# A deformable-sampling stage: offsets of all tiles ahead of the value blocks, and ScalarE as the only copier of the blocks

## The diff under test

TensorE makes the offsets of all eight tiles first, then the value blocks of all eight. ScalarE copies the eight offset tiles, takes the sigmoid, copies both halves of the value blocks of tiles 0 to 5, makes the hat functions, and copies tiles 6 and 7. VectorE copies no value blocks. The semaphore `p_vcp` now counts two copies per tile, and `p_vcv` is gone.

```diff
@@ -64,6 +64,7 @@
 VBANKS = 5
 HIDS, HBANKS = 8, 3
 RINGS = 4
+EARLY_TILES = 6
 F16_ROOM = 2.0 ** 14
 X_SCALE = 2.0 ** 10
 SHIFTS = (0, 1, WW, WW + 1)
@@ -288,7 +289,7 @@
         p_d, p_dcp, p_v, p_vcp, p_sig, p_frac, p_abs, p_hat, p_done = (
             sem("p_d"), sem("p_dcp"), sem("p_v"), sem("p_vcp"), sem("p_sig"), sem("p_frac"), sem("p_abs"),
             sem("p_hat"), sem("p_done"))
-        p_low, p_vcv = sem("p_low"), sem("p_vcv")
+        p_low = sem("p_low")
         p_tab = [sem(f"p_tab{n}") for n in range(VT)]
         p_pad = sem("p_pad")
         g_blocks, g_again = [sem(f"g_blocks{n}") for n in range(2 * GA)], sem("g_again")
@@ -380,8 +381,7 @@
 
             def table_rows(b, parity):
                 for i in range(T):
-                    sp.wait_ge(p_vcp, T * b + i + 1)
-                    sp.wait_ge(p_vcv, T * b + i + 1)
+                    sp.wait_ge(p_vcp, 2 * (T * b + i + 1))
                     rows = slice(PAD + i * P, PAD + (i + 1) * P)
                     sp.dma_start(tables[parity][rows], vt[i % VT].rearrange("p g q c -> p (g q c)")).then_inc(p_tab[i % VT], 16)
 
@@ -649,17 +649,16 @@
                     if not (isinstance(b, int) and b == 0 and i < 2):
                         pe.wait_ge(p_dcp, T * b + i - 1)
                     sampled(P_MISC[i % 2][:, 0:D_COLS], XS16, i * P, V_COLS, G_COL).then_inc(p_d, 1)
+                for i in range(T):
                     if not (isinstance(b, int) and b == 0 and i < 2):
-                        pe.wait_ge(p_vcp, T * b + i - 1)
-                        pe.wait_ge(p_vcv, T * b + i - 1)
+                        pe.wait_ge(p_vcp, 2 * (T * b + i - 1))
                     for half in range(2):
                         for q in range(2):
                             mm = sampled(bank(2 * (i % 2) + half)[:, q * G * GC:(q + 1) * G * GC],
                                          XS16, i * P + SHIFTS[2 * half + q], 0, V_COLS)
                         mm.then_inc(p_v, 1)
                 pe.wait_ge(p_dcp, T * (b + 1))
-                pe.wait_ge(p_vcp, T * (b + 1))
-                pe.wait_ge(p_vcv, T * (b + 1))
+                pe.wait_ge(p_vcp, 2 * T * (b + 1))
 
             def cover(b):
 
@@ -914,15 +913,20 @@
                     act.wait_ge(p_d, T * b + i + 1)
                     nc.scalar.activation(D[:, i, :], P_MISC[i % 2][:, 0:D_COLS], ACT.Identity,
                                          scale=scaling[:, 3, 1:2]).then_inc(p_dcp, 1)
-                    if i >= VT or not isinstance(b, int):
-                        act.wait_ge(p_tab[i % VT], 16 * (T // VT * b + i // VT))
-                    act.wait_ge(p_v, 2 * (T * b + i) + 1)
-                    nc.scalar.activation(vt[i % VT][:, :, 0:2, :].rearrange("p g q c -> p q g c"),
-                                         bank(2 * (i % 2), 2 * G * GC).rearrange("p (q g c) -> p q g c", q=2, g=G),
-                                         ACT.Copy, scale=1.0 / X_SCALE).then_inc(p_vcp, 1)
                 act.wait_ge(p_dcp, T * (b + 1))
                 nc.scalar.activation(sg, D[:, :, OFF_SC:OFF_WT], ACT.Sigmoid).then_inc(p_sig, 1)
 
+                def table_tiles(tiles):
+                    for i in tiles:
+                        if i >= VT or not isinstance(b, int):
+                            act.wait_ge(p_tab[i % VT], 16 * (T // VT * b + i // VT))
+                        for half in range(2):
+                            act.wait_ge(p_v, 2 * (T * b + i) + half + 1)
+                            nc.scalar.activation(vt[i % VT][:, :, 2 * half:2 * half + 2, :].rearrange("p g q c -> p q g c"),
+                                                 bank(2 * (i % 2) + half, 2 * G * GC).rearrange("p (q g c) -> p q g c", q=2, g=G),
+                                                 ACT.Copy, scale=1.0 / X_SCALE).then_inc(p_vcp, 1)
+
+                table_tiles(range(EARLY_TILES))
                 act.wait_ge(p_frac, b + 1)
                 nc.scalar.activation(hat0, x0, ACT.Abs).then_inc(p_abs, 1)
                 act.wait_ge(p_abs, 2 * b + 1)
@@ -930,6 +934,7 @@
                 nc.scalar.activation(hat1, x0, ACT.Abs, bias=consts[:, 1:2]).then_inc(p_abs, 1)
                 act.wait_ge(p_abs, 2 * b + 2)
                 nc.scalar.activation(hat1, hat1, ACT.Relu, scale=-1.0, bias=1.0).then_inc(p_hat, 1)
+                table_tiles(range(EARLY_TILES, T))
                 wait_alone(act, p_tab[0], 16 * (T // VT) * (b + 1))
 
             def pick_tables(b):
@@ -1248,14 +1253,6 @@
                     low = XS16[C:, half * 512:(half + 1) * 512]
                     V.scalar_tensor_tensor(out=low, in0=P_MISC[half][C:], scalar=X_SCALE, in1=low,
                                            op0=ALU.mult, op1=ALU.subtract).then_inc(p_low, 1)
-
-                for i in range(T):
-                    if i >= VT or not isinstance(b, int):
-                        wait_alone(dve, p_tab[i % VT], 16 * (T // VT * b + i // VT))
-                    dve.wait_ge(p_v, 2 * (T * b + i) + 2)
-                    V.tensor_scalar_mul(vt[i % VT][:, :, 2:4, :].rearrange("p g q c -> p q g c"),
-                                        bank(2 * (i % 2) + 1, 2 * G * GC).rearrange("p (q g c) -> p q g c", q=2, g=G),
-                                        1.0 / X_SCALE).then_inc(p_vcv, 1)
 
                 dve.wait_ge(p_sig, b + 1)
                 xy = D[:, :, OFF_XY:OFF_SC].rearrange("p t (s l) -> p t s l", l=2)
```

## The computation

```python
v = (x @ v_w + v_b).reshape(b_, h_, w_, G, C)                  # G = 8 groups, C = 32 channels
deform = (x @ qd_w + qd_b).reshape(b_, h_, w_, G, K, 2)        # K = 9 taps
scale = (x @ qs_w).reshape(b_, h_, w_, G, K, 1) + dscale
deform = (deform + prior) * jax.nn.sigmoid(scale) * MAX_SCALE
weights = (x @ qw_w + qw_b).reshape(b_, h_, w_, G, K)
px, py = ww + deform[..., 0], hh + deform[..., 1]
x0, y0 = jnp.floor(px), jnp.floor(py)
# samp: the four neighbours of (px, py) in v, bilinear, zero outside the image
out = jnp.einsum('bhwgkc,bhwgk->bhwgc', samp, weights)
x = x + out.reshape(b_, h_, w_, G * C) @ out_w + out_b
```

## Where the time went without the edit

| | before |
|---|---|
| time, median of 3 (lowest to highest) | 2890.22 us (2888.91 to 2895.27) |
| profiled execution: time, span | 2893.1 us, 2891.3 us |
| busy: PE, DVE, ACT, POOL | 73%, 68%, 849 us, 48% |
| mean granted TensorE clock | 0.868 |
| chain that ended last: PE, DVE, issue, POOLq, POOL, ACT | 33%, 30%, 20%, 6%, 5%, 3% |

### One profiled run, no edit

One profiled execution on the slowest core, in us unless ns is written; L12 is line 12 of the kernel. 1 busy time (PEld: TensorE's weight loads), 2 busy tenths in 40 slices (PEclk: granted clock), 3 DMA queues, 4 the chain that ended last, 5 costly groups with the idle time before them and its releaser, 6 DMA issues.

```text
span 2891.3 us, 60053 instructions
## 1 busy us (share of the span) xinstructions
PE 2105.1 (73%) x16418; PEld 1524.3 (53%) x16418; DVE 1959.8 (68%) x3387; ACT 848.8 (29%) x1308; POOL 1402.0 (48%) x1322
## 2 busy tenths in 40 slices
PE   3755597356858885888588858885888598858857
PEld 2433243255546654665466546564656466646745
DVE  6999705644577767766776687668766876687635
ACT  1333103200423332334233323432333143323122
POOL 0000003056655665666566656664666566645563
PEclk9877798667989997999799979997999798979968
DMA  5100110122232223222222232223222322232211
GB/s 115 44 29 29 34 73 4 73 53 55 58 100 58 62 58 100 64 62 58 97 64 60 60 98 61 61 63 96 58 63 72 92 56 61 58 100 51 61 49 26
DMA packets 148272, 183.23 MB, mean 63 GB/s; under 512 B 46573, under 2 KB 116635, under 8 KB 145677
## 3 DMA queue, kind: packets, MB, share of 16 engines
q0 software_dynamic: 42176, 85.49, 12.4%
q1 hardware_dynamic: 96320, 88.68, 9.5%
q10 hardware_dynamic: 9278, 3.84, 0.7%
HBM read 141.97 MB, written 35.92 MB: 62 GB/s over the span
## 4 chain that ended last, share of the span: by engine, by line
PE 33%; DVE 30%; issue 20%; POOLq 6%; POOL 5%; ACT 3%; DMA 2%; DVEq 2%; ACTq 0%; SPq 0%
PE psum L714 6%; PE psum L610 6%; POOL arena L463 5%; PE psum L727 4%; PE psum L594 4%; DVE arena L1416 4%; PE psum L556 4%; PE psum L581 3%; POOLq L476 2%; DVE arena L1387 2%; POOLq L487 2%; PE psum L619 2%; PE psum L697 1%; PE psum L582 1%; DVE arena L1340 1%
## 5 line engine op out<-in xcount | busy, mean ns | idle before, releaser
L463 POOL DMA_INDIRECT arena<-corner_table,arena x1299 | 1378.8, 1061 | 968.3 <-issue 951.6
L714 PE MATMUL psum<-ident,arena 128*128 128x128 f32 x4608 | 638.0, 297 | 228.3 <-DVE arena L1416 217.9
L1416 DVE TENSOR_TENSOR arena<-arena 128x1152 f32<-128x1152 f32 x480 | 624.3, 1354 | 151.3 <-POOLq L448 119.7
L714 PEld LDWEIGHTS psum<-ident,arena 128*128 128x128 f32 x4608 | 570.1, 155 | 283.0 <-issue 280.7
L956 ACT ACTIVATE arena<-psum 128x512 f32<-128x512 f32 x128 | 76.5, 598 | 995.7 <-PE psum L714 995.7
L900 ACT ACTIVATE arena<-psum,biasT,w1scale 128x512 f32<-128x512 f32 x512 | 355.0, 783 | 45.6 <-PE psum L594 44.8
L727 PE MATMUL psum<-arena 128*128 128x128 f16 x4608 | 276.1, 224 | 13.8 <-issue 12.5
L727 PEld LDWEIGHTS psum<-arena 128*128 128x128 f16 x4608 | 273.3, 101 | 16.6 <-issue 16.0
L610 PE MATMUL psum<-arena,w 128*64 128x512 f32 x1024 | 247.9, 605 | 0.0
L432 POOL MEMSET arena<- 128x17280 f32 x1 | 14.5, 14502 | 476.9 <-DVE scaling L1471 476.9
L594 PE MATMUL psum<-XT,w_high 128*128 128x512 f16 x512 | 200.7, 392 | 27.2 <-DVE X L1395 11.9
(11 more groups left out here) (237 smaller groups left out, 2702.6 us busy)
## 6 DMA issues: line engine op xcount, KB each, us to landing
corner_table<-arena SPq DMA_DIRECT2D x64, 512.0 KB
arena<-corner_table SPq DMA_DIRECT2D x512, 64.0 KB
arena<-corner_table,arena POOLq DMA_INDIRECT x1299, 2.7
arena<-c_dft SPq DMA_DIRECT2D x16, 1024.0 KB, 4.8
arena<-L_ffn_W ACTq DMA_DIRECT2D x4, 512.0 KB
out_dram<-X SPq DMA_DIRECT2D x8, 256.0 KB, 3.7
w<-L_ffn_W ACTq DMA_DIRECT2D x2, 512.0 KB
arena<-c_taps SPq DMA_DIRECT2D x1, 392.0 KB
```

Of the source, the lines that this page charges most:

```text
L463: pool.indirect_dma_start(out=ring[:, slot, k, :], out_offset=None, in_=table_rows_of[parity], in_offset=bass.IndirectOffsetOnAxis(ap=ista ...
L714: mm = nc.tensor.matmul(P_TA[g // 4][:, g % 4 * P:(g % 4 + 1) * P], prod[:, slot, k, :], ident[:, :], start=(k == 0), stop=(k == K - 1), i ...
L1416: V.tensor_tensor(prod[:, slot].rearrange("p k (q c) -> p (k q) c", q=4), ring[:, place].rearrange("p k (q c) -> p (k q) c", q=4), weights ...
```

## Expected

One sampling-stage chain was taken to set the pace: TensorE's offsets and value blocks, ScalarE's sigmoid, VectorE's coordinate steps. Starting these 9.2 us earlier in 8 images gives 74 us, less about 5: 2821 us, range 2806 to 2856.

## Measured

The kernel now needs 2.7% less time.

| | before | after |
|---|---|---|
| time, median of 4 beside each other | 2890.94 us | 2812.68 us (2811.58 to 2814.29) |
| profiled execution: time, span | 2893.1, 2891.3 us | 2812.0, 2810.2 us |
| busy: PE, DVE, ACT, POOL (us) | 2105.1, 1959.8, 848.8, 1402.0 | 2130.0, 1915.8, 877.5, 1420.5 |
| mean granted TensorE clock | 0.868 | 0.884 |

The ratio is 0.9728 (95% interval 0.9711 to 0.9745): 78 us less. The rows shown ahead of the prediction are of the eighth and last image's stage; the texts there call it the seventh. Here is the chain of waits in the same stage of the kernel after (start, length, what). It answers to the earlier trace rows: L917 is the sigmoid, with its table load just before it, L1259 VectorE's first coordinate step and L1321 the step that asks for `hat0`.

What follows compares the result with a forecast made beforehand.

Steps and rivals of the forecast that it cites:

- 8 images times 9.2 us (74 us): Sampling stage: sigmoid waits for offsets alone, so VectorE's coordinate steps start at about 2532.7 instead of 2541.86, in each image.
- about 5 for the first image and late blocks: Deduction of about 5 us from the 74 us gain, for first-image differences and late value blocks.
- The net of 69 us: Whole-kernel gain forecast: 74 us from the earlier coordinate starts over 8 images, less about 5 us.
- 5.5: Stage start: after the first offset product (2525.09), seven more tiles of 0.72 us end at 2530.1; last copy takes 0.50 us.
- the low clock throughout: TensorE at the stage's start: each offset tile costs three products of 0.24 us, 0.72 us.
- taking VectorE's copies away shortens next to nothing by itself: Sampling stage: VectorE's value-block copies wait for TensorE (1.45 us idle before one), so removing them alone shortens nothing.
- the moved work stays hidden: ScalarE's twelve copies end about 2541, hat0 is ready by 2544, stores end near 2552, picks use TensorE's idle 2550 to 2560.
- The rival: Behind the stage: later stores and picks or GpSimd's gathers hold the interpolation, 9 us return as wait; about 2892 us; 0.06 slower, 0.06 within 0.2%.

## Review

### Why the prediction was right, and where its terms were off

Forecast: 2821 us, from the sigmoid no longer waiting for the value blocks, 8 images times 9.2 us (74 us) less about 5 for the first image and late blocks. Measured: 2812.68 us, 78 us less than before.

- **The main cause is the earlier start of VectorE's serial coordinate run, which begins 2.03 us behind the last offset copy instead of behind ScalarE's last block copy.** Counted from ScalarE's first token copy, it began at 17.8 to 20.2 us before and at 10.0 to 10.7 us after, 69.4 us less over eight images, of 81.1 us between the two traces; its length stayed (261.9 and 262.4 us in sum). With the sigmoid moved back behind the block copies (and the last four copies moved ahead of the hats) the kernel took 2903.79 us: the runs began 88.9 us later in sum and the time grew by 91.1 us.
- **The net of 69 us met the measured 69.4 by luck: both of its terms were off, by about as much.** The 9.2 us per image came from the last image, whose run had begun at 20.1 us, with a granted clock of 0.73 in its stage. That image gained 10.0 us and three others 9.4 to 9.5, but four, whose runs had begun at 17.8 us at 0.77, about 7.8; the mean is 69.4 / 8 = 8.7 us, 69 us instead of 74. The 5 us taken off did not arise: the first image gained 9.5 us, and the run grew by 0.5 us in sum. The other 9 us by which the measured gain exceeds the forecast are not of this mechanism (see what stays open). In the last image the change did 0.8 us better than forecast: from the end of the first offset product to the end of the last offset copy it took 5.02 us, not 5.5, and 0.3 us came from a quicker start. The forecast had the low clock throughout; the granted clock was 0.59 on the mean from 2457 to 2458 and 1.00 from 2458 to 2460, when the offsets were done, and the last copies came in pairs (0.96 us for two).
- **That taking VectorE's copies away shortens next to nothing by itself was right.** The reason given was that these copies wait for TensorE. With ScalarE as the only copier but the old order the kernel took 2885.67 us against 2887.86, and the stage kept TensorE's pace of 1.68 us per tile. Nor was the order worth anything without the copier: with the new order and VectorE still copying its halves it took 2895.06 us, and the finished sigmoid lay 10 us until VectorE, which executes its instructions in order, had come through its copies. The two parts only work together.
- **That the moved work stays hidden was right.** `hat0` was ready 4.7 us before VectorE asked for it; the picks ended at about 36 us and VectorE took the first at 47.6. The slack is not large: with all sixteen copies behind the hats VectorE's run was 1.2 us longer on the mean (9.2 us over eight images), mostly in waiting for the last stores to the corner table, and the kernel took 2821.89 us, about 9 us more.
- **The rival, that the time comes back as a wait behind the stage, did not happen.** The time between the stages was 1637.9 us before and 1627.0 after, so none of the gain was eaten there.
- **The clock does not carry the gain.** The mean granted clock rose from 0.868 to 0.884, and in the stages of images 2 to 8 from between 0.73 and 0.77 to between 0.84 and 0.86; TensorE was busy for 22 to 25 us of each of these stages before and for 26 to 27 us of the shorter ones after. With the sigmoid moved behind the blocks the clock (0.869) and the gain went together, so that run does not tell them apart. With all sixteen copies behind the hats the clock in these stages was 0.74 to 0.80, near that of before, and the runs still began at 10.0 to 10.6 us and the kernel took 2821.89 us.

**What stays open:** Of the 81.1 us between the two traces 69.4 are the earlier start, and 10.9 lie between the stages, where the change edits nothing. Of these, 8.3 us are in one place: the time ahead of the last stage was 239.7 us in the trace of before and 231.4 in that of the change. In the traces of the four experiments it was 231.5 to 233.1 us, and their times between the stages add up to 1628.1 to 1633.0 us, be the runs early or late and whether VectorE copied or not; so neither the early sigmoid nor VectorE's copies explain it. The kernel before alone varied between 2881.72 and 2894.04 us, and its one trace is of a long execution (2893.1 us), so scatter is the likely reason; what made that one stretch long is not shown.

### What to carry to other kernels

When a long serial run on one engine hangs on a small first part of another stage, take that part out and run it ahead for all tiles; check that neither producer nor consumer has other work standing in front of it in program order, since undoing either half of the change lost the whole gain here. Move the displaced work under the serial run, and look for the wait that then comes last (here the stores of the last tiles) to see how far it can be moved. Size the term on all instances of the stage, not on one: here the start of the run before varied by 2.4 us between images (17.8 us where the stage's granted clock was 0.77, 19.4 to 20.2 where it was 0.63 to 0.75).

### What the runs showed of the hardware

- ScalarE's copies of 128x512 from PSUM take less time in a row than their single times add up to: in the kernel after, one takes 0.60 us, two in a row take 1.08 us and four 2.04 us. The Trainium skill, "ScalarE: Activation LUTs", What ACT_TABLE_LOAD costs, says that back-to-back ACTIVATEs overlap by about 93 ns; these rows agree, with 0.12 us. As the only copier in the old order ScalarE kept TensorE's pace of 1.68 us per tile, where an offset copy and two block copies add up to 0.50 + 2 x 0.60 = 1.70 us and 1.9 us with waits had been expected.
- In the kernel after, the table load ahead of the sigmoid took 1.283 us in all its executions, and in the last image the sigmoid began 1.30 us after the load had begun (2460.19 and 2461.49). The same section of the Trainium skill gives 1283 ns for the load, which agrees, and some 1380 ns of drain for a switch besides; no such time lies between the load and the sigmoid here, nor between the last offset copy and the load, and the measurement decides.
